# The transposed x in memory: strided rows of 2,064 bytes, or pieces in one run with rows of 2,112 bytes

## What was changed

The host lays x out as (half, piece, partition, 2, 264) in place of (half, partition, 4, 258), so each piece is one run of memory. Each row of a `k` chunk is filled up with zeros from 258 to 264 elements; the tile of raw x on chip has the same 264 columns. ScalarE and VectorE read the first 258 of them. The number, order and place of the loads stay, and so do the other tiles' shapes.

```diff
 XCOLS = HALF + 2
+
+XPAD = 264
@@
-        x_raw = sb("x_raw", [P, 2, KC, XCOLS])
+        x_raw = sb("x_raw", [P, 2, KC, XPAD])
@@ load_x
                 k = slice(n * KC // 2, (n + 1) * KC // 2)
-                sp.dma_start(x_raw[:, h, k, :], xT[h, :, k, :]).then_inc(x_in[h][n], 16)
+                sp.dma_start(x_raw[:, h, k, :], xT[h, n]).then_inc(x_in[h][n], 16)
@@ x_high
-                act.activation(x_hi[:, h, k, :], x_raw[:, h, k, :], ACT.Copy).then_inc(x_hi_ready, 1)
+                act.activation(x_hi[:, h, k, :], x_raw[:, h, k, 0:XCOLS], ACT.Copy).then_inc(x_hi_ready, 1)
@@ x_low
-                dve.tensor_tensor(x_lo[:, h, k, :], x_raw[:, h, k, :], x_hi[:, h, k, :].bitcast(F32),
+                dve.tensor_tensor(x_lo[:, h, k, :], x_raw[:, h, k, 0:XCOLS], x_hi[:, h, k, :].bitcast(F32),
                                   ALU.subtract).then_inc(x_low_ready, 1)
@@ kernel (host)
-            "xT": np.stack([part.T.reshape(KC, P, XCOLS).transpose(1, 0, 2) for part in halves]),
+            "xT": np.stack([np.pad(part.T.reshape(2, KC // 2, P, XCOLS).transpose(0, 2, 1, 3), [(0, 0)] * 3 + [(0, XPAD - XCOLS)])
+                            for part in halves]),
```

## The program it belongs to

```python
def attn(x, ax, WQ, bQ, WK, bK, WV, bV, WO, bO):     # x (4, 1024, 512), ax (4, 512), 16 heads of 64
    q = (x @ WQ + bQ).reshape(B, L, nh, d)
    k = (x @ WK + bK).reshape(B, L, nh, d)
    ak, av = (ax @ WK + bK), (ax @ WV + bV)           # one key and value of the condition
    pad_k = jnp.pad(k, ((0, 0), (1, 1), (0, 0), (0, 0)))
    k_shift = jnp.stack([pad_k[:, t:L + t] for t in range(3)], axis=3)
    K = jnp.concatenate([akb, k_shift], axis=3)       # condition, left, own, right
    V = jnp.concatenate([avb, k_shift], axis=3)
    alphas = softmax(einsum('blhd,blhjd->blhj', q, K) / sqrt(d), axis=-1)
    att = einsum('blhj,blhjd->blhd', alphas, V).reshape(B, L, nh * d)
    return att @ WO + bO
out = x + attn(x, cond, ...)                          # float32
```

## Where the time went without the edit

| | before |
|---|---|
| time, median of 3 | 92.77 us (92.5 to 93.12) |
| time of the profiled execution | 92.73 us |
| its span, slowest core | 90.9 us (cores 89.6 to 90.9) |
| granted TensorE clock | 1.0 on all cores |
| PE busy | 85.5 us (94%) |
| DVE busy | 60.8 us (67%) |
| POOL busy | 52.3 us (58%) |
| ACT busy | 34.8 us (38%) |
| chain that ended last | PE 73%, DMA 9%, DVE 8%, the rest 2% or less each |
| x loads | 4 of 258 KB, median 5.7 us from issue to landing |

### One profiled run, no edit

The page is one execution under the profiler, slowest core; times in us unless marked ns, Lnnn a source line. Parts: engine busy times, 40 slices in busy tenths (PEclk is TensorE's granted clock), DMA queues, the critical chain, the costliest instruction groups (busy, mean ns, idle before and its releaser), DMA issues.

```text
span 90.9 us, 1658 instructions; the slowest of 8 cores (89.6 to 90.9 us)
## 1 busy us (share of the span) xinstructions
PE 85.5 (94%) x638; PEld 73.7 (81%) x638; DVE 60.8 (67%) x98; ACT 34.8 (38%) x83; POOL 52.3 (58%) x56
## 2 busy tenths in 40 slices
PE   5999889999999999999999999999999999999960
PEld 4767679998899998699999799979588856886830
DVE  1074234134044999978994988998865899888960
ACT  6225298645819350039625303332230042224100
POOL 0050089999975500007879999999940089796000
PEclk9999999999999999999999999999999999999999
DMA  1998989889999967896862200000004990000083
GB/s 19 300 186 234 307 279 209 214 199 313 276 251 322 243 144 148 287 254 232 140 178 53 101 0 7 0 0 0 0 0 50 210 196 12 4 0 0 0 330 132
DMA packets 7592, 13.25 MB, mean 146 GB/s; under 512 B 1056, under 2 KB 1312, under 8 KB 7584
## 3 DMA queue, kind: packets, MB, share of 16 engines
q1 hardware_dynamic: 7056, 12.10, 48.2%
q0 software_dynamic: 528, 1.05, 6.6%
HBM read 12.10 MB, written 1.05 MB: 145 GB/s over the span
## 4 chain that ended last, share of the span: by engine, by line
PE 73%; DMA 9%; DVE 8%; SPq 2%; issue 2%; POOL 1%; DVEq 1%; ACT 1%
PE ps_q L294 25%; PE ps_k L294 21%; DMA raw<-in_wk 9%; PE ps_o L349 6%; PE ps_k L376 4%; PE ps_k L372 3%; PE ps_k L373 3%; PE ps_o L372 2%; DVE value_terms_apart L554 2%; PE ps_o L373 2%; PE ps_o L376 2%; POOL wk_lo L676 1%; DVE wk_lo L566 1%; DVE raw L574 1%; DVE value L561 1%
## 5 line engine op out<-in xcount | busy, mean ns | idle before, releaser
L676 POOL TENSOR_TENSOR wk_lo<-raw,wk_hi 128x512 fp32r<-128x512 f32 x8 | 10.3, 1288 | 11.5 <-ACT wk_hi L440 11.5
L676 POOL TENSOR_TENSOR wo_lo<-raw,wo_hi 128x512 fp32r<-128x512 f32 x8 | 10.6, 1340 | 10.6 <-ACT wo_hi L440 10.6
L554 DVE SCALAR_TENSOR_TENSOR value_terms_apart<-keys,key_to_value,ps_s 128x768 f32<-128x768 f32 x12 | 12.0, 1003 | 1.3 <-PE ps_s L362 1.3
L683 POOL TENSOR_TENSOR pair_value<-value_terms_apart 128x256 f32<-128x256 f32 x11 | 8.5, 770 | 6.8 <-DVE value_terms_apart L554 6.7
L464 ACT ACTIVATE keys<-ps_k,neg_cond_key 128x257 f32<-128x257 f32 (+1 forms) x16 | 7.6, 476 | 11.1 <-PE ps_k L294 11.0
L545 DVE SCALAR_TENSOR_TENSOR score_terms_apart<-ps_q,biases,keys 128x768 f32<-128x768 f32 x8 | 8.1, 1012 | 5.0 <-PE ps_q L294 5.0
L294 PE MATMUL ps_k<-x_hi,wk_hi 128*128 128x258 f32 (+1 forms) x64 | 10.8, 289 | 0.6 <-ACT wk_hi L440 0.6
L294 PE MATMUL ps_k<-x_lo,wk_hi 128*128 128x258 f32 (+1 forms) x64 | 11.0, 288 | 0.1
L294 PE MATMUL ps_q<-x_hi,wq_hi 128*128 128x256 f32 x64 | 11.0, 291 | 0.0
L294 PE MATMUL ps_k<-x_hi,wk_lo 128*128 128x258 f32 (+1 forms) x64 | 10.6, 285 | 0.1
L294 PE MATMUL ps_q<-x_hi,wq_lo 128*128 128x256 f32 x64 | 10.5, 283 | 0.0
(11 more groups left out here) (76 smaller groups left out, 156.6 us busy)
## 6 DMA issues: line engine op xcount, KB each, us to landing
raw<-in_wk SPq DMA_DIRECT2D x8, 256.0 KB, 6.2
raw<-in_wq SPq DMA_DIRECT2D x8, 256.0 KB, 6.2
raw<-in_wv SPq DMA_DIRECT2D x8, 256.0 KB, 6.1
raw<-in_wo SPq DMA_DIRECT2D x8, 256.0 KB, 4.8
x_raw<-in_xT SPq DMA_DIRECT2D x4, 258.0 KB, 5.7
raw<-in_x SPq DMA_DIRECT2D x4, 256.0 KB, 3.1
raw<-in_bo POOLq DMA_DIRECT2D x1, 1024.0 KB, 10.3
out<-raw SPq DMA_DIRECT2D x3, 256.0 KB, 2.1
```

The lines of the kernel that those rows point to most:

```text
L554: dve.scalar_tensor_tensor(value_term[n % V_SLOTS], window(c, h), key_to_value[:, c:c + 1], alpha, ALU.add, ALU.mult).then_inc(value_term_ ...
L676: pool.tensor_tensor(w_lo[w][:, c, :], raw_slot(item), w_hi[w][:, c, :].bitcast(F32), ALU.subtract).then_inc(w_low_pool, 1)
L683: pool.tensor_tensor(pair_value[:, n % PAIRS, :], own[:, 0, :], own[:, 1, :], ALU.add).then_inc(pair_ready, 1)
```

## Timing with the edit

The kernel needs nearly the same time, 0.42% less.

The kernel after took 92.5 us (median of 20 executions, 92.01 to 93.52), the kernel before 93.0 us (median of 20, 92.18 to 93.57, the three of the table above among them). The ratio is 0.9958, with a 95% interval from 0.9938 to 0.9977: about 0.39 us faster, small but clear of the noise. Executions in a slower state of the chip, in which some cores run longer at a lower granted clock (one of the kernel after, 93.52 us), stand in the medians but not in the ratios. The profiled execution took 92.01 us, with a span of 90.2 us on its slowest core (89.5 to 90.2 over the cores). It is the fastest of the twenty: over the nineteen that count in the ratio the slowest core's span is 90.7 us on average, so its trace shows the kernel at its best.

The account below looks back on a forecast made before the run. The prediction took the kernel as bound by TensorE from about 12 us, with only the start belonging to transfers. Minus 0.2 us for aligned rows plus 0.04 us for padding gave 92.6 us, range 91.7 to 93.4.

Parts of the forecast that it names:

- the change pays only through the landing of the second key weights: At the start, the chain waits on this piece, copied at 10.90 us; the change pays only by moving that landing.
- an earlier x by itself is worth nothing: On ScalarE at the start, x work is done before the weights at 10.90 us; earlier x only means earlier waiting.
- The sum's term of minus 0.2 us for aligned rows: In the x loads at the start, aligned rows were to save 0.2 us; padding was to add 0.04 us.
- pieces in one run might crowd the memory and cost 1 us: All cores reading at once land the second key weights 1 us later: 93.8 us; slower by over 1% had 0.14.
- the strongest way to slower: Pieces in one run crowd memory, second key weights land 1 us later: 93.8 us; slower by over 1% had 0.14.
- the first x piece was not slow: From 1.0 to 3.75 us the slices add up to 563 KB, at up to 417 GB/s, so odd row starts weren't slow.
- only bandwidth could help: Bandwidth x gives back could help at the start; at most 1.1 us if the dip were wholly the second piece's.

Follow-up runs that it names:

- the gaps: Unpadded x pieces apart from each other, rows 4,128 bytes apart with unused bytes between, changed from the kernel with one run alone; 92.58 us, ratio 0.9997 to before.

## Afterwards

### Why the prediction was right on the time and wrong on the cause

The forecast was 92.6 us and most likely no change beyond 1%; the kernel after took 92.5 us, 0.42% less than before (interval 0.23% to 0.62%). The main cause of that gain is that each x piece is now one run of memory. With one run and no padding the kernel took 92.03 us (ratio 0.9919, 0.9886 to 0.9952); with the padding and no run it took 92.89 us (1.0007, 0.9976 to 1.0038); and with x unpadded, in separate pieces, but with its rows 4,128 bytes apart, it took 92.58 us (0.9997, 0.9971 to 1.0023), on another chip.

**That the change pays only through the landing of the second key weights** was right. In all eight cores of the kernel before, the span is the start of the copy of these weights plus 80.0 to 80.2 us. The latest core copies them at 10.90 us before and at 10.07 us after, and the slowest core's span went from 90.9 to 90.2 us in those two profiles. Most of the difference between the two is there by 10 us. The profile after is the kernel's fastest execution, so it shows more than the 0.39 us of the timing. In it the second key weights no longer set the time: on the slowest core the first query weights, which land at 7.47 us, have taken over.

**That an earlier x by itself is worth nothing** held as well for the kernel before: ScalarE had its second x piece at 8.36 us on the slowest core of before and then stood 1.81 us idle until the second key weights came.

**The sum's term of minus 0.2 us for aligned rows** was the step that failed. Its sign was that of the result, but the cause was not: padding alone gave nothing, and when all 32 weight pieces got odd row starts on top of the change, the kernel took 92.35 us (0.9943, 0.9910 to 0.9976), as without them. The prediction saw no gain in one run of memory. That is the term that belongs in its place: about minus 0.39 us with the padding, and about minus 0.75 us without, where the rows are still not on whole 64 bytes. That 92.6 us came so close to 92.5 us was therefore luck: a term that no row gave, for the wrong cause, had about half the size of the right one.

**That pieces in one run might crowd the memory and cost 1 us**, the strongest way to slower, had the wrong sign: the one run was the gain.

**That the first x piece was not slow, and that only bandwidth could help**, was read off a rate summed over sixteen transfer engines. The rate is no better after the change (234 GB/s from 1 to 12 us on the slowest core, 233 before), and the middle engine delivers its part of the second key weights at 8.26 us, no earlier than the 8.19 us of before. But a landing is the last engine's: 10.01 us before and 9.79 us after on average over the cores, 10.88 and 10.05 us in the latest core. A rate hides that, and the prediction had no term for it.

**The time also follows the slowest of eight cores.** On the chip where both were timed, the mean span of all cores fell from 90.26 us (before) to 89.78 us (one run, no padding), and the mean of the slowest core's from 90.98 to 90.26 us. Some 0.24 of these 0.72 us is therefore narrower spread. The rest of the execution, time less slowest span, was 1.79 us before and 1.80 us there.

What stays open: why separated x rows let the last engine fall behind, and at which transfer the lag begins. The first x piece doesn't tell: its last engine comes at 4.63 us before and at 4.47 us with one run and no padding (means over the cores), but at 4.48 us with the gaps too, which showed no gain. Sharing a stretch of memory between two pieces is probably not the reason, since the rows with gaps show no gain either; but these were timed on a chip where the one run alone was not. Nor is it a rule for all loads: with the weights' rows 4,224 bytes apart and interleaved in pairs the kernel took 92.01 us (0.9895, 0.9845 to 0.9945). With gaps in place of the interleaving it took 92.50 us (0.9983, 0.9955 to 1.0012), with the second key weights early and the third late in the trace. Whether the padding costs part of the gain of the one run is open too: 0.9958 with it and 0.9919 without, with intervals that overlap, from separate timings.

### What to carry to other kernels

Where a transfer ends a start, look at its landing in every core and at its last engine, not at the rate: here the middle engine was at 8.2 to 8.3 us in both traces, and the last one came at 10.9 and 10.1 us in the latest core. And look at more than one execution, since a trace can be of the best or the worst one. When a change in layout does two things, time each alone; here the padding alone did nothing and the run of memory alone gave the gain. Whether one run helps another load has to be tried, since weights of this kernel that were interleaved in pairs were no slower than weights in one run.

### What the runs showed of the hardware that was not expected

- The last of sixteen engines can be some 2 us behind the middle one within the first six transfers of a kernel: for the second key weights 8.19 us against 10.01 us on average over the cores before the change, 10.88 us in the latest core.
- Rows of 2,048 bytes at a pitch of 2,064 bytes, in memory and on chip, took the same median of 84 ns per packet as rows in one run (means of 123 and 116 ns, one execution each).
- Weight rows 4,224 bytes apart, interleaved in pairs, were no slower than weights in one run (92.01 us from four executions, 0.9895 of the kernel before).
